# Four scatters of a batch spaced by three waits, a tile loop of 143, and one output pair weighed by ScalarE

### What does this kernel compute?

```
x = layernorm(x + attn(x))                     # part 1
x = layernorm(x + cross(x, ctx))               # part 2
x = layernorm(x + ffn(x))                      # part 3

def cross(q, kv):      # per batch
    qp = q @ Wq.T; idx = argmax(qp @ kv.T); mem = kv[idx]
    mk, mv = split(mem @ Wkv.T)
    out = softmax(heads(qp) @ mk.T / sqrt(8)) @ mv     # 16 heads
    return out @ Wc.T
def ffn(x):
    probs = softmax(x @ router_w + router_b); topw, topi = top_k(probs, 4)
    combine = one_hot(topi) * topw / sum(topw)
    return sum_e (gelu(x @ w1[e] + b1[e]) @ w2[e] + b2[e]) * combine[:, e]
```

### What was edited?

1. `scatter` gets a flag `paced`, true in the steps in which POOL also builds keys (batches 0 to 24). With it the second of the four scatters waits for DVE's first maximum of this step (batch c+1), the third for `x2_ready` of this step (batch c-3, the rows written between the second and third maximum), the fourth for the last maximum of this step.
2. NT becomes 143. The tile loops run 11 rounds of 12, then 11 tiles written out; nothing past the end is loaded or turned in, and SP no longer waits for such loads. The table of tiles has 144 entries in place of 156.
3. In the last stage pair 1 is weighed by ACT, with eight activations of 128x128, in place of POOL. `shift3` is two `tensor_scalar` with two per-partition scalars each, in place of one `scalar_tensor_tensor` over both batches. PE runs eleven matmuls of 128x512 whose results nobody reads (`keep_busy`), one after each of the last seven tiles' results have landed and four more, ahead of the sums.

```
+                    if paced and r == 1:
+                        pool.wait_ge(s("mx_ready"), NQ * (b + 7) + 1)
+                        pause(pool)
+                    if paced and r == 2:
+                        pool.wait_ge(s("x2_ready"), b + 4)
+                        pause(pool)
+                    if paced and r == 3:
+                        pool.wait_ge(s("mx_ready"), NQ * (b + 7) + NQ)
+                        pause(pool)
                     pool.indirect_dma_start(words, bass.IndirectOffsetOnAxis(ap=slots[p][:, r:r + 1], axis=0),
                                             xrow[p][:, r, 0:RW], None).then_inc(s(f"scattered{p}"), 16)
...
-                    scatter(i, c - 6)
+                    scatter(i, c - 6, there(i, c + 1))
...
-        NT = N_TOK * TOP // P + NE
+        NT = N_TOK * TOP // P + NE - 1
+        ROUNDS = NT // UNROLL
...
-        NL_ = NT + UNROLL
+        NL_ = (ROUNDS + 1) * UNROLL
...
-                with sp.Fori(0, NT // UNROLL) as i:
+                with sp.Fori(0, ROUNDS - 1) as i:
                     load(i * UNROLL + UNROLL, 16 * i + 16)
+                load(ROUNDS * UNROLL, 16 * ROUNDS, NT - ROUNDS * UNROLL)
...
-        BY_POOL = [f for f in range(NF) if f % 4 != 0]
+        BY_DVE, BY_ACT = [f for f in range(NF) if f % 4 == 0], [1]
+        BY_POOL = [f for f in range(NF) if f not in BY_DVE and f not in BY_ACT]
...
+            def keep_busy():
+                pe.matmul(banks[4][:, :], ident[:, :], X[:, 0:4, :].rearrange("p b e -> p (b e)"), start=True, stop=True)
...
+            for n in range(NT - 7, NT):
+                pe.wait_ge(s(f"y_out{n % UNROLL}"), 16 * (n // UNROLL) + 16)
+                keep_busy()
+            for n in range(4):
+                keep_busy()
...
+            def weigh(f):
+                act.wait_ge(s(f"rows_in{f % YB}"), 16 * (uses(f % YB) + f // YB) + 16)
+                for c in range(FB):
+                    for j in range(TOP):
+                        y = yin[f % YB][:, c, j * E:(j + 1) * E]
+                        ins = act.activation(y, y, ACT.Copy, scale=gates[:, FB * f + c, j:j + 1])
+                ins.then_inc(s("weighed_by_act"), 1)
...
-                dve.scalar_tensor_tensor(nm3[f % 4][:, :], mv3[f % 4][:, :, 0], -1.0, rs3[f % 4][:, :], ALU.mult, ALU.mult).then_inc(s("nm3_ready"), 1)
+                for c in range(FB):
+                    ins = dve.tensor_scalar(nm3[f % 4][:, c:c + 1], mv3[f % 4][:, c, 0:1], rs3[f % 4][:, c:c + 1], -1.0, ALU.mult, ALU.mult)
+                ins.then_inc(s("nm3_ready"), 1)
```

More of the change, by code:

```diff
@@ L374, in _, with load @@
                 row = [regs.enter_context(sp.register(f"row{j}")) for j in range(QUAD)]
-                def load(i, written):
-                    for p in range(UNROLL):
+                def load(i, written, tiles=UNROLL):
+                    for p in range(tiles):
                         if p % QUAD == 0:
@@ L955, in _ @@
                     outputs(UNROLL * i + d, d)
+            for n in range(ROUNDS * UNROLL, NT):
+                if n + LEAD_T < NT:
+                    turn_in(n + LEAD_T, 16 * ROUNDS + 16, (n + LEAD_T) % UNROLL)
+                if n + LEAD_H < NT:
+                    hidden(n + LEAD_H, (n + LEAD_H) % UNROLL)
+                outputs(n, n % UNROLL)
             def expert_sum(f):
-                if f in BY_DVE:
+                if f in BY_ACT:
+                    pe.wait_ge(s("weighed_by_act"), BY_ACT.index(f) + 1)
+                elif f in BY_DVE:
                     pe.wait_ge(s("weighed_by_dve"), BY_DVE.index(f) + 1)
@@ L1223, in _ @@
                     hidden(UNROLL * i + d + LEAD_H, (d + LEAD_H) % UNROLL)
+            for n in range(ROUNDS * UNROLL, NT):
+                if n + LEAD_T < NT:
+                    turned(n + LEAD_T, (n + LEAD_T) % UNROLL)
+                if n + LEAD_H < NT:
+                    hidden(n + LEAD_H, (n + LEAD_H) % UNROLL)
             act.preload_act_table_set("natural_log_exp_and_others")
@@ L1676, in _, with tile @@
                     expert_weights(d, d, col[d])
-                def tiles(i, written):
-                    for d in range(UNROLL):
-                        if d % QUAD == 0:
-                            dve.reg_load(col, tile_col[0:1, bass.ds(UNROLL * i + d + QUAD, QUAD)])
-                        results_out(UNROLL * i + d, written, d)
-                        dve.wait_ge(s("y_ready"), UNROLL * i + d + 1 + 3)
-                        expert_weights(UNROLL * i + d + QUAD, d, col[d % QUAD])
-                tiles(0, None)
-                with dve.Fori(1, NT // UNROLL) as i:
-                    tiles(i, 16 * i)
+                def tile(i, written, d, more=True):
+                    if d % QUAD == 0 and more:
+                        dve.reg_load(col, tile_col[0:1, bass.ds(i + QUAD, QUAD)])
+                    results_out(i, written, d)
+                    if more:
+                        dve.wait_ge(s("y_ready"), i + 1 + 3)
+                        expert_weights(i + QUAD, d, col[d % QUAD])
+                for d in range(UNROLL):
+                    tile(d, None, d)
+                with dve.Fori(1, ROUNDS) as i:
+                    for d in range(UNROLL):
+                        tile(UNROLL * i + d, 16 * i, d)
+                for n in range(ROUNDS * UNROLL, NT):
+                    tile(n, 16 * ROUNDS, n % UNROLL, n + QUAD < NT)
             for p in range(4):
@@ L1693, in _ @@
             assert chain == GATE_STEPS
+            dve.sem_inc(s("gates_ready"), 1)
             def gather(f):
```

44 lines of the change are left out of this document (26 added, 18 removed).

### Where does the old version spend its time?

How to read it: one execution, slowest core, us unless ns; L and a number is a source line. 1 busy time by engine, 2 the same in 40 slices (tenths; PEclk the granted TensorE clock), 3 DMA queues, 4 the chain that set the end, 5 groups by cost and what they waited for, 6 DMA issues and landing times.

```text
span 790.6 us, 17513 instructions
## 1 busy us (share of the span) xinstructions
PE 592.9 (75%) x4222; PEld 474.8 (60%) x4222; DVE 455.4 (58%) x1551; ACT 392.4 (50%) x1124; POOL 400.4 (51%) x496
## 2 busy tenths in 40 slices
PE   5787887897988888888887605776788676767395
PEld 2465566575766666666665405766777575657374
DVE  4788997586565555454665485444444443444276
ACT  4577894575444444444454304444444444444226
POOL 3767552014544444444555573555555555565392
PEclk9988999699575556655766556898888989998799
DMA  5000101122222122212116542222222222222392
GB/s 174 15 28 15 36 2 30 37 54 63 62 62 58 54 56 57 61 52 61 50 54 166 178 122 72 69 71 68 76 78 74 72 70 70 65 73 68 107 376 81
DMA packets 88395, 60.01 MB, mean 76 GB/s; under 512 B 39292, under 2 KB 78850, under 8 KB 88096
## 3 DMA queue, kind: packets, MB, share of 16 engines
q1 hardware_dynamic: 78496, 42.12, 19.5%
q0 software_dynamic: 8704, 16.87, 6.5%
q10 hardware_dynamic: 1152, 0.53, 0.2%
HBM read 33.10 MB, written 23.21 MB: 71 GB/s over the span
## 4 chain that ended last, share of the span: by engine, by line
PE 47%; issue 9%; another core or an unknown queue 7%; DVE 7%; ACT 3%; POOL 3%; DMA 2%; POOLq 1%; ACTq 0%; DVEq 0%; SPq 0%
PE bank L937 12%; PE bank L944 10%; PE bank L929 6%; PE bank L747 5%; PE bank L721 3%; POOL xs L566 3%; PE bank L738 2%; DVE mx L1415 2%; PE bank L965 2%; PE bank L713 1%; PE bank L850 1%; PE bank L729 1%; ACT hid L1213 1%; ACT xinT L1206 1%
## 5 line engine op out<-in xcount | busy, mean ns | idle before, releaser
L592 POOL DMA_INDIRECT ys<-yout,xin x144 | 142.9, 992 | 122.0 <-DVE yout L1670 77.1
L937 PE MATMUL bank<-xinT,wcur 128*128 128x128 f32 x584 | 111.2, 321 | 66.8 <-ACT xinT L1206 61.1
L566 POOL DMA_INDIRECT xs<-xrow,slots x128 | 128.3, 1003 | 41.7 <-issue 41.7
L937 PEld LDWEIGHTS bank<-xinT,wcur 128*128 128x128 f32 x584 | 91.2, 223 | 81.2 <-ACT xinT L1206 61.1
L1213 ACT ACTIVATE hid<-bank,wcur 128x128 f32<-128x128 f32 x292 | 91.3, 365 | 81.5 <-PE bank L937 62.5
L1415 DVE TENSOR_REDUCE mx<-bank 128x4 f16<-128x308 f32 x128 | 61.2, 478 | 111.7 <-remote 63.4
L1670 DVE TENSOR_TENSOR yout<-bank,wcur 128x128 f32<-128x128 f32 x144 | 41.8, 290 | 124.8 <-PE bank L944 98.3
L944 PE MATMUL bank<-wcur,hid 128*128 128x128 f32 x576 | 100.1, 302 | 0.0
L556 POOL TENSOR_TENSOR bd<-src,bmask 101x308 f16<-101x308 f16 x32 | 22.3, 697 | 153.4 <-DVE w L1422 120.5
L1111 ACT ACTIVATE Ex<-bank 77x512 f32<-77x512 f32 x128 | 72.8, 589 | 38.4 <-remote 29.9
L944 PEld LDWEIGHTS bank<-wcur,hid 128*128 128x128 f32 x576 | 88.8, 221 | 0.0
(11 more groups left out here) (214 smaller groups left out, 1257.5 us busy)
## 6 DMA issues: line engine op xcount, KB each, us to landing
xin<-xs SPq DMA_DIRECT2D x156, 64.5 KB
yin<-ys SPq DMA_DIRECT2D x16, 512.0 KB
qs<-qtrip SPq DMA_DIRECT2D x96, 32.0 KB
ys<-yout,xin POOLq DMA_INDIRECT x144
xTg<-xT_dram SPq DMA_DIRECT2D x8, 256.0 KB, 3.0
X<-x_dram SPq DMA_DIRECT2D x1, 2048.0 KB, 9.8
x1s<-X SPq DMA_DIRECT2D x32, 64.0 KB, 1.8
qtrip<-qhl SPq DMA_DIRECT2D x32, 64.0 KB
```

The lines of the kernel that those rows point to most:

```text
L566: pool.indirect_dma_start(words, bass.IndirectOffsetOnAxis(ap=slots[p][:, r:r + 1], axis=0), xrow[p][:, r, 0:RW], None).then_inc(s(f"scatt ...
L592: pool.indirect_dma_start(ys, bass.IndirectOffsetOnAxis(ap=xin[p][:, :].bitcast(U32)[:, E:RW], axis=0), yout[p][:, :], None, bounds_check= ...
L937: mm = pe.matmul(psH[p % 3][:, c * P:(c + 1) * P], wcur[p % QUAD][:, c * P:(c + 1) * P], xinT[p % 4][:, :], start=True, stop=True)
```

### How fast was the old version?

| | |
|---|---|
| median of 3 runs | 793.53 us (793.5 to 794.67) |
| the profiled execution | 792.32 us |
| its span in the trace | 790.6 us |
| busy in the span | PE 592.9, PEld 474.8, DVE 455.4, POOL 400.4, ACT 392.4 us |
| mean granted TensorE clock | 0.785 of 2.4 GHz |

### Faster or slower?

The edit saved 5.9% of the run time.

| | before | after |
|---|---|---|
| median | 794.1 us (4 runs, 793.5 to 799.42) | 749.17 us (4 runs, 744.7 to 751.77) |
| the profiled execution | 792.32 us | 744.7 us |
| its span | 790.6 us | 742.9 us |

The ratio is 0.9414, with a 95% interval from 0.9353 to 0.9475: 5.9% faster. The forecast was 725.6 us, its range 692 to 768.

What follows compares the result with a forecast made beforehand. Closely spaced scatters were taken to hold PE's signals in the 24 steps. From 792.3 us, -61.2 (waits), -4.0 (tiles) and -2.7 (last stage) gave 724.4, plus 1.2 to the median: 725.6 us, range 692 to 768.

Steps and rivals of the forecast that it cites:

- What bounds the kernel: In the 24 steps, close scatters hold PE's signals until about 1.9 us after the last began; steps take 10.15 us.
- The three waits: Between a step's scatters: spacing them cuts the step from 10.15 to 7.6 us, -61.2 us over 24 steps.
- the floor of 6.3: Length in us of the loop that bounds a step, if no PE signal is held.
- the trio's 8.2: Step length in us if three scatters again stand 1.3 us apart and hold PE's signals.
- Two in a row with a pause seem harmless: Read off scatters in the tiles: two close ones hold nothing, three in a row do; no size of its own.
- The keys behind the fourth scatter: In the steps, the next keys queue on POOL behind the new fourth wait and PE waits, a loss of 0.7 us.
- 143 tiles: In the tile loops: one tile less, 1.8 us, and no load past the end, 2.2 us; sum -4.0 us.
- Last stage: Pair 1 weighed on ACT lets PE's sums end at 781.1 instead of 783.8, if the new shifts stay short: -2.7 us.
- Rival 3: Scatters are not the cause; the step stays at 10.15 us and only -6.7 us remains: 786.8 us, chance 0.10.
- Rival 4: A lone scatter holds PE's signals too, three holds in series, step 11.0 us: slower, 807.2 us, chance 0.06.
- Rival 1: The steps reach 6.3 us, because nothing is held when PE is quick or the waits always fall between: 694.4 us, chance 0.25.
- Rival 2: Each step keeps one held signal and PE works at 1.2 GHz for much of it, step 9.0 us: 759.2 us, chance 0.17.

Runs made afterwards that it cites:

- Experiment 1: The changed kernel without the three waits between the scatters of a batch: 780.96 us against 786.85 for the kernel before, ratio 0.9914.
- experiment 2: The changed kernel with a POOL write of 640 elements per partition in place of each of the three waits: 723.96 us, ratio to the kernel before 0.9213.
- experiment 4: The changed kernel with only the third scatter's wait kept, so the scatters stand as two pairs: 741.36 us, ratio to the kernel before 0.9419.
- experiment 5: The changed kernel with a POOL write of 320 elements per partition in place of each of the three waits: 740.99 us, ratio to the kernel before 0.9311.
- experiment 6: The changed kernel, waits replaced by one 640-element write between second and third scatter, 320-element writes in the tiles, eight output buffers: 734.09 us, ratio to before 0.9191.
- experiment 3: The changed kernel with the third scatter waiting for DVE's third maximum in place of the normalised rows: 731.64 us, ratio to the kernel before 0.9305.
- experiment 8: The changed kernel without PE's eleven matmuls that nobody reads: 746.8 us, ratio to the kernel before 0.9422.
- experiment 10: The changed kernel with the last stage's shift as one scalar_tensor_tensor again: 750.14 us, ratio to the kernel before 0.9383.
- experiment 9: The changed kernel with eight output buffers in the last stage instead of four: 746.15 us, ratio to the kernel before 0.9327.
- experiment 11: The changed kernel, waits replaced by 512-element POOL writes, 320-element writes behind the tiles' scatters, eight output buffers: 701.65 us, ratio to the kernel before 0.8845.

### Why was the prediction right or wrong, point by point?

**What bounds the kernel: right.** Experiment 1 puts the step back to 10.08 us with the waits alone taken out, experiment 2 takes it to 7.64 with distance alone. One reading was too neat: only DVE's start stands 1.95 us behind the fourth scatter. ACT's, at 299.97, stands 0.50 behind it and 1.77 behind the third (298.20), so a signal isn't always held until the last one.

**The three waits: the mechanism right, the term too large by 21 us** (-40.1 instead of -61.2), since the step is 8.48 us and not 7.6. The loop that the text walked through can be measured piece by piece (means of the trace):

| piece of the loop | forecast, us | measured, us |
|---|---|---|
| last maximum's end to the fourth scatter's start | 0.16 | 0.82 |
| from there to the first maximum's end | 2.91 | 2.90 |
| first maximum's end to the last one's | 3.1, and 1.3 for a held signal and the clock | 4.76 |

The forecast's pieces are 7.47, rounded up on the way to 7.6. The largest mis-sized term is the first: 0.16 us was read off a scatter of the kernel before, which had nothing to wait for, and one that waits for a maximum starts 0.82 us behind it. That is 0.66 us per step, 16 of the 21 us. Why it takes 0.82 us, no run tells. The rest is the third piece, 0.36 us per step. Its allowance was the middle between the floor of 6.3 and the trio's 8.2, because a late signal would break up the trio. The steps were not something in between but two kinds in turn: short ones of some 8.2 with one signal held for 1.5 us, and long ones of 8.8 with nothing held, a clock of 0.74 and 7.71 us of PE's work. That the short ones meet the trio's 8.2 is luck: the fourth maximum was held and not the third, and the 0.82 us made up the difference. That the long ones break up because the short ones end late is a guess; no run tests it. "Two in a row with a pause seem harmless" was read off a distance of 1.79 us, and experiments 4 to 6 show that pairs and distances of 1.5 to 1.7 are not.

**The keys behind the fourth scatter: right.** They were priced at some 0.7 us per step; PE waited 21.0 us for them in the whole span, 20.6 of it in the 24 steps, some 0.86 per step (0.2 us in the kernel before). They matter more the better the rest gets (33.5 us in experiment 3).

**143 tiles: right**, -5.1 for -4.0. From the last scatter to the first load of a pair it took 4.55 us before (740.75 to 745.30) and 2.29 after (696.21 to 698.50), so the load past the end gave 2.3 as forecast. The tiles themselves took 260.85 / 143 = 1.82 us each, as forecast. The stretch from part 2 to the tiles, costed at nothing, gave 1.9; from batch 24's first scatter to the first tile's load experiment 1, without the waits, is also 1.5 us shorter than before (50.97 against 52.43), so most of it belongs to the shorter table and loops. Which part of them, no run tells.

**Last stage: wrong in three steps of its working**, -0.9 for -2.7, though with a spread of 3.2 us between traces of one and the same stage neither number can be held against the other; what can is the order of events. First, the extra matmuls: "all but four can be done before the last result lands" overlooked that they stand behind PE's wait for the last tile's bias, done at 695.35. All eleven ran from 695.61 to 706.98, 3.5 us past DVE's first weighing instead of at most 1.8; in experiment 8 the end came no earlier without them, since the clock pays it back. Second, that DVE weighs late because of the long shifts: they were short now and the weighings long instead (experiment 10). Third, what came next when the shifts were short was not looked for: the first store. It stood in the idle column of the earlier trace rows (1.6 us behind `out_dram`) and was passed over; experiment 9 shows that it hid 3.6 us. ACT's eight activations took 2.4 us and not 3.5, which PE, still at the extra matmuls, did not notice.

**The rivals.** Rival 3 (scatters not the cause) was priced at the other edits' 6.7 us, and experiment 1 measured 5.9; it is ruled out as an account of the rest. Rival 4 (a lone scatter holds the signals) is ruled out by experiments 2 and 11. Rival 1, the floor, failed for the reason given against it. Rival 2, a cold step of 9.0 us with a held signal in each, describes the length of every second step (8.8) and its low clock, but those hold no signal. With 8.48 us the outcome lies just outside the forecast's own bounds for the step (6.9 to 8.4) and between it and rival 2.

**The median**: the profiled execution was the fastest of four and stands 4.5 us below the median, where 1.2 were assumed, so 3.3 of the 23.6 us between forecast and median are the spread of runs.

**The signs named beforehand**: DVE's waits below 25 us (9.3 by the label, 16.0 by the matmuls' ends), clock above 0.75 (0.80), no four scatters 1.3 apart and no load between the last result and the first pair all came; the 24 steps in 182 us did not (203.5), and the shifts are 0.2 and not 0.13 us.

### What carries over to other kernels?

When an engine's waits show no releaser, put them beside the starts of GpSimd's indirect DMAs: here signals were prompt when each indirect DMA of 128 rows had some 1.7 us for itself, and closer ones cost more than the waiting or the idle writes that kept them apart. Space them by something that doesn't depend on the engine you mean to speed up, because waits tied to its signals stop spacing just when it gets quick. A wait that is put into the loop that sets the pace has a price of its own (0.66 us per step here): read it off an instruction that does wait. Before costing a stage by one bound, look at what is next: the store that ACT waited for was in the rows of before.

### What did the runs show of the hardware?

- PE's signals reached DVE and ACT late when indirect DMAs of 128 rows came close: with four in 3.9 us 63 of 300 recorded updates were over 1 us late, in 4.4 us 60 of 274, in 4.8 us 33 of 264, in 5.2 us 4 of 187 and in 5.5 us 1 of 205. Most of the held maxima began 1.6 to 2.1 us behind the start of the last indirect DMA. One in the events of the kernel before: logits whose matmul ended at 287.56 were signalled at 290.95. The signal itself comes late, and not its reading; but the trace models a matmul's end, so it can't tell a signal sent late from a result finished late. Why PE's signals and indirect DMAs meet at all, no run shows.
- A scatter on POOL that waited for a maximum of DVE started 0.81 or 0.82 us behind its end, in all 24 steps; the first of a step, whose semaphores had long been up, started 0.16 us behind POOL's instruction before it.
- A GpSimd write of 640 elements per partition took 0.65 us alone and 0.82 on average beside DVE's copies of 642 elements, which went from 0.50 to 0.70 us.
- A DVE multiplication of 1024 elements per partition with both inputs in SBUF took 1.21 us, and up to 2.84 when POOL did the same kind of work.
- A store of 128 KB issued behind 16 loads of 512 KB on one queue landed 8.9 us after its issue; the median of the 16 stores is 1.7 us.
